# Two chained matmuls of an expert layer: the order of their parts on the tensor engine

### What does this kernel compute?

```python
B, S, D, H, E, K = (8, 4096, 128, 512, 8, 2)
...
for e in range(E):
    h = jax.nn.relu(jnp.einsum('bsd,hd->bsh', x, W1[e]) + b1[e])
    y = jnp.einsum('bsh,dh->bsd', h, W2[e]) + b2[e]
    out = out + combine[..., e:e + 1] * y
```

### Which lines change?

PE works two blocks ahead in place of one, and takes turns: one chunk of the first matmul of block b+2, then one quarter of the second matmul of block b, four times. The two look-ups of a block's expert stand together at its head. Ahead of the loop the first matmul of two blocks is done. DVE's low halves follow the same order. The matmuls and their number are the same. `passes` issues the three matmuls of lines 334 to 336.

```diff
@@ -1125,14 +1125,14 @@
         def rounds(eng, step):
 
             for j in ring:
-                step(j, j, 0)
+                step(j, j, 0, j)
             with eng.Fori(1, NBLK // RING - 1) as i:
                 for j in ring:
-                    step(RING * i + j, j, i)
+                    step(RING * i + j, j, i, j)
             for j in ring:
-                step(NBLK - RING + j, j, NBLK // RING - 1)
-
-        last = lambda b: isinstance(b, int) and b == NBLK - 1
+                step(NBLK - RING + j, j, NBLK // RING - 1, j)
+
+        AHEAD = 2
         block = ctx.enter_context(nc.Block())
 
         @block.sync
@@ -1172,40 +1172,51 @@
 
         @block.tensor
         def _(pe):
-            def up(b, j, e, i):
-                pe.wait_ge(x_loaded[j], 16 * (i + 1))
-                for c in range(CH):
-                    wait_from(pe, h_f32, 4 * b + c - 3)
-                    passes(pe, HB[c][:, :], lambda s: W1[:, s, bass.ds(e * HID + c * P, P)],
-                           lambda s: xT[j][:, s, :], True, True).then_inc(h_ps, 1)
-
-            def down(b, j, e):
+            def who(b):
+                return pe.value_load(owner[0:1, bass.ds(b, 1)], min_val=0, max_val=E - 1)
+
+            def up_c(b, j, e, i, c):
+                if c == 0:
+                    pe.wait_ge(x_loaded[j], 16 * (i + 1))
+                wait_from(pe, h_f32, 4 * b + c - 3)
+                passes(pe, HB[c][:, :], lambda s: W1[:, s, bass.ds(e * HID + c * P, P)],
+                       lambda s: xT[j][:, s, :], True, True).then_inc(h_ps, 1)
+
+            def open_y(b, j, v, e):
                 wait_from(pe, y_sb, b - RING + 1)
                 rows = b2rows[:, m, bass.ds(e * P, P)].rearrange("k (o d) -> k o d", o=1).to_broadcast([2, GT, P])
                 pe.matmul(YB[j][:, :].rearrange("p (q d) -> p q d", q=GT), k["ones16"][:, :], rows,
                           start=True, stop=False, skip_group_check=True)
-                pe.wait_ge(h_lo, 4 * b + 4)
+
+            def down_q(b, j, v, e, q):
+                o = YB[j][:, q * P:(q + 1) * P]
+                for c in range(CH):
+                    t = passes(pe, o, lambda s: hs[j][:, s, c, q * P:(q + 1) * P],
+                               lambda s: W2[:, s, bass.ds(e * HID + c * P, P)], False, c == CH - 1)
+                return t
+
+            for b in range(AHEAD):
+                e = who(b)
+                for c in range(CH):
+                    up_c(b, b, e, 0, c)
+
+            def step(b, j, i, v):
+                more = not isinstance(b, int) or b + AHEAD < NBLK
+                ahead = who(b + AHEAD) if more else None
+                e = who(b)
                 for q in range(GT):
-                    o = YB[j][:, q * P:(q + 1) * P]
-                    for c in range(CH):
-                        t = passes(pe, o, lambda s: hs[j][:, s, c, q * P:(q + 1) * P],
-                                   lambda s: W2[:, s, bass.ds(e * HID + c * P, P)], False, c == CH - 1)
+                    if more:
+                        up_c(b + AHEAD, (j + AHEAD) % RING, ahead, i + (j + AHEAD) // RING, q)
+                    if q == 0:
+                        open_y(b, j, v, e)
+                        pe.wait_ge(h_lo, 4 * b + 4)
+                    t = down_q(b, j, v, e, q)
                 t.then_inc(y_ps, 1)
-
-            def who(b):
-                return pe.value_load(owner[0:1, bass.ds(b, 1)], min_val=0, max_val=E - 1)
-
-            up(0, 0, who(0), 0)
-
-            def step(b, j, i):
-                if not last(b):
-                    up(b + 1, (j + 1) % RING, who(b + 1), i + (j + 1) // RING)
-                down(b, j, who(b))
             rounds(pe, step)
 
         @block.scalar
         def _(act):
-            def step(b, j, i):
+            def step(b, j, i, v):
                 e = act.value_load(owner[0:1, bass.ds(b, 1)], min_val=0, max_val=E - 1)
                 wait_from(act, y_ps, b - RING + 1)
 
@@ -1233,13 +1244,14 @@
                 dve.scalar_tensor_tensor(out=hs[j][:, 1, c, :], in0=hf[c][:, :], scalar=AS, in1=hs[j][:, 0, c, :],
                                          op0=ALU.mult, op1=ALU.subtract).then_inc(h_lo, 1)
 
-            for c in range(CH):
-                lo(0, 0, c)
-
-            def step(b, j, i):
+            for b in range(AHEAD):
                 for c in range(CH):
-                    if not last(b):
-                        lo(b + 1, (j + 1) % RING, c)
+                    lo(b, b, c)
+
+            def step(b, j, i, v):
+                for c in range(CH):
+                    if not isinstance(b, int) or b + AHEAD < NBLK:
+                        lo(b + AHEAD, (j + AHEAD) % RING, c)
                 dve.wait_ge(tagged[j], 16 * (i + 1))
                 dve.wait_ge(y_ps, b + 1)
                 wait_from(dve, y_stored[j], 16 * GT * i)
```

### What does the profiler show before the change?

How to read it: one execution, slowest core, us unless ns; L and a number is a source line. 1 busy time by engine, 2 the same in 40 slices (tenths; PEclk the granted TensorE clock), 3 DMA queues, 4 the chain that set the end, 5 groups by cost and what they waited for, 6 DMA issues and landing times. The chain is left out here.

```text
span 1779.2 us, 27656 instructions
## 1 busy us (share of the span) xinstructions
PE 970.6 (55%) x7976; PEld 573.6 (32%) x7977; DVE 915.0 (51%) x2424; ACT 721.4 (41%) x1215; POOL 782.1 (44%) x764
## 2 busy tenths in 40 slices
PE   1079999944140018888883555553000079888860
PEld 1034444423140005554552233222000045555540
DVE  5968787788731005554542666665200035554534
ACT  0268878844140016665662233232000056665630
POOL 2412222222487744565564222221577735656550
PEclk8589999975555559998996555555555589999985
DMA  6084000000443123332331111100311143333309
GB/s 165 0 298 171 1 0 0 0 1 0 128 145 116 52 58 64 68 75 60 64 65 31 49 37 36 35 12 1 129 54 52 51 65 69 71 69 69 67 16 283
DMA packets 207801, 121.38 MB, mean 68 GB/s; under 512 B 136912, under 2 KB 182098, under 8 KB 207480
## 3 DMA queue, kind: packets, MB, share of 16 engines
q1 hardware_dynamic: 179048, 80.45, 17.8%
q0 software_dynamic: 18176, 33.88, 5.8%
q10 hardware_dynamic: 10512, 6.29, 1.3%
HBM read 37.11 MB, written 66.72 MB: 58 GB/s over the span
## 5 line engine op out<-in xcount | busy, mean ns | idle before, releaser
L928 POOL DMA_INDIRECT slots<-ROWS,pos x256 | 266.9, 1043 | 103.9 <-issue 77.4
L1165 POOL DMA_INDIRECT results<-e2ys,e2label x156 | 172.8, 1108 | 138.0 <-DVE e2ys L1247 95.2
L1165 POOL DMA_INDIRECT results<-e1ys,e1label x156 | 170.8, 1095 | 141.9 <-DVE e1ys L1247 101.2
L1215 ACT ACTIVATE e1hf<-bank,VT 128x512 f32<-128x512 f32 x156 | 104.6, 687 | 220.1 <-PE bank L336 207.4
L1233 DVE SCALAR_TENSOR_TENSOR e1hs<-e1hf,e1hs 128x512 f16<-128x512 f32 x156 | 104.9, 693 | 171.7 <-ACT e1hs L1220 147.7
L1233 DVE SCALAR_TENSOR_TENSOR e2hs<-e2hf,e2hs 128x512 f16<-128x512 f32 x156 | 105.0, 694 | 164.5 <-issue 114.3
L334 PE MATMUL bank<-e2xT,W 128*128 128x512 f16 x156 | 64.5, 413 | 197.5 <-DMA e2xT<-slots 185.9
L699 POOL TENSOR_TENSOR a_Z<-a_Z,a_H 128x512 f32<-128x512 f32 x48 | 61.0, 1272 | 220.1 <-ACT a_Z L596 220.1
L1215 ACT ACTIVATE e2hf<-bank,VT 128x512 f32<-128x512 f32 x156 | 104.3, 687 | 105.7 <-PE bank L336 81.8
L334 PE MATMUL bank<-e1xT,W 128*128 128x512 f16 x156 | 66.2, 425 | 140.0 <-DMA e1xT<-slots 131.3
L334 PE MATMUL bank<-W,e2hs 128*128 x624 | 114.4, 224 | 9.4 <-issue 8.3
(11 more groups left out here) (296 smaller groups left out, 2882.9 us busy)
## 6 DMA issues: line engine op xcount, KB each, us to landing
slots<-W SPq DMA_DIRECT2D x78, 260.0 KB, 4.0
c_G<-results SPq DMA_DIRECT2D x32, 256.0 KB, 3.2
d_G<-results SPq DMA_DIRECT2D x32, 256.0 KB, 6.2
w_stage<-in_L_ffn_W_dram SPq DMA_DIRECT2D x2, 2048.0 KB
slots<-ROWS,pos POOLq DMA_INDIRECT x256
kept<-w_OUT SPq DMA_DIRECT2D x4, 1024.0 KB
W<-kept SPq DMA_DIRECT2D x2, 2048.0 KB
out_dram<-X ACTq DMA_DIRECT2D x16, 256.0 KB, 6.0
```

The lines of the kernel that those rows point to most:

```text
L928: pool.indirect_dma_start(out=slots, out_offset=bass.IndirectOffsetOnAxis(ap=k["pos"][:, c, t:t + 1], axis=0), in_=k["ROWS32"][:, t, :], i ...
L1165: pool.indirect_dma_start(out=k["results"][m], out_offset=bass.IndirectOffsetOnAxis(ap=label[:, GT * b + q, 0:1], axis=0), in_=ys[b % RING ...
L1215: act.activation(hf[c][:, :], HB[c][:, :], func, bias=VT[:, bass.ds(e * CH + b1_col + c, 1)], scale=1 / PS).then_inc(h_f32, 1)
```

### How long did it take before?

| | before |
|---|---|
| time, median of 3 runs | 1778.4 us (1771.34 to 1782.05) |
| the profiled execution: time, span | 1781.14 us, 1779.2 us |
| PE, DVE, ACT, POOL busy over the span | 55%, 51%, 41%, 44% |
| the bias matmul that opens a block's outputs (128x512, mean) | 386 ns |
| PE waiting for ACT or for DVE, 1480 to 1640 us | 0.3 us and 0.3 us, once each |
| PE idle ahead of the first matmuls of L334 on xT, 1480 to 1640 us, 21 blocks | 6.4 us |

### What happened to the run time?

Run time went up by 4.8%.

The changed kernel takes 1870.6 us, median of 10 runs, against 1780.2 us of before (also 10): the ratio is 1.0482, with an interval of 1.0434 to 1.0530. The ratio is taken from fast runs; three slower ones of the changed kernel, which its median includes, are left out of it. The profiled execution spans 1865.3 us against 1779.2, 86 us more. All but a few of them are in the two expert stages, from the first matmul on xT to the last short matmul: 294.8 and 293.2 us before, 334.0 and 334.2 us after, 80 us together.

What follows compares the result with a forecast made beforehand. PE was taken to bound the two expert stages. Covering half of the strings and half clock gains 64 us, the exposed second look-up costs 23: 41 us faster, 1738 us, with a range of 1675 to 1795 us.

Steps and rivals of the forecast that it cites:

- What bounds the stage: Two expert stages: PE sets the pace, busy 84% and 86%; a block takes 7.6 us, needs 5.7 at full clock.
- gaps and half clock: Expert stages, 5.8 us over the work per three-block iteration: 2.8 PE idle, about 0.9 at block heads; rest half clock.
- The cause of the strings: Second matmul: 48 short matmuls ask for two instructions each 0.055 us during a later block's transposing load; instructions come late.
- The remedy: Expert stages: long matmuls among short ones cover late instructions, saving half of 4.9 us an iteration over 26 iterations, 64 us.
- strongest rival: Strings follow the number of instructions fetched beside transposes, so they stay: about 1801 us; slower by over 1% had chance 0.20.
- The second look-up: Block's head: both register loads stand there, nothing hides the second; estimated 0.3 us, 78 times, 23 us lost.
- The distance of two blocks: Expert stages: a block more of distance removes waits that hardly exist; PE waited for ACT or DVE 0.6 us in 160.

### Why was the prediction wrong?

The forecast was 1738 us, 41 us faster, with 1675 to 1795 as its range; 1870.6 us were measured, 4.8% slower.

**The main cause.** Cutting a block's two matmuls into four alternating turns costs 47 us. Two blocks ahead without alternation the kernel took 1.009 times the time of before, with two turns per block 1.018, with four (and a single look-up at the head) 1.035. An estimated 7 of the 47 us are the look-up of block b, which three long matmuls hide less well than twelve: the gaps that follow it are 11 us against 4. Most of the cost is there only where GpSimd scatters rows: with plain stores in place of the scatters, the alternation adds 8 us to an expert stage and not 27. How a scatter holds PE back in steps of 0.7 us, and why turns make more of it, no run here shows.

**What bounds the stage: right.** PE sets the pace. The prediction put a block at 5.7 us of work at full clock in 7.6; by the distances of the matmuls' starts it is 427 us for 78 blocks, 5.5, since the bias matmul costs 0.26 us and not the 0.4 of its duration. With the scatters gone a stage of 39 blocks ran in 236 us, 6.1 us a block. The rest of the 7.6 us was gaps and half clock, as the prediction said, though their sizes were off: over both stages it had some 78 us for half clock and 49 for strings (3.0 and 1.9 us in each of 26 iterations), where the trace of before has 36 and 80. The distances are 0.055 us from one short matmul to the next at 2.4 GHz and 0.11 us at 1.2 GHz. They agree with the Trainium skill, "TensorE: Matmul & The Clock Gate", section "Wait — 56ns, not 53.3ns?", which gives about 56 ns from one matmul of 128 columns to the next at 2.4 GHz and 107 ns at 1.2 GHz.

**The cause of the strings: the step that failed first.** Strings are rows of gaps over 0.15 us inside a block, in which PE waits for nothing that the profile shows; the kernel before has 80 us of them. The prediction read them as late instructions, held up by the transposing load of a later block, since one stood beside them. Leaving out the loads changed the time by 0.2% and made the strings no shorter (86 us against 80). Writing PE's loop out, so that seven packets of instructions move where one did, changed the time by 0.3%, though the strings grew to 97 us. Putting plain stores in place of GpSimd's scatters took 36 of the 40 us of strings out of a stage and shortened it by 57 us. The scatters stand in the same timeline rows as the loads. GpSimd works in 57% of the stages and in 60% of the strings' time, which does not point at it. The DMA packets say more, and they lay in the trace of the kernel before: packets of the scatters' queue were under way in 19% of the stages and in 31% of the strings' time, those of the queue of the loads in 29% and 26%. It is a lean and no proof, but it goes the same way in the trace of the changed kernel (17% and 26%, against 25% and 27%). Whether instructions reach PE late in a string for some reason that goes with the scatters is open.

**The remedy: the step with the wrong sign.** Long matmuls between short ones were to cover half of the strings and of the half clock (the time that PE loses by running at 1.2 GHz), 64 us. In a string PE advances one step in 0.7 us whatever the matmul: in one of the changed kernel three long ones stood 0.70 and 0.72 us apart in place of 0.22, and over the kernel before the median step was 0.68 us for short and 0.70 for long matmuls. Long ones do not shorten the step, and the strings grew from 80 to 109 us, the cost of half clock from 36 to 71 us. The prediction's strongest rival said that strings would stay as they were; they grew, which no branch of it allowed for, and the measured time lies above the rival's 1801 us as well.

**The second look-up: right in mechanism and size, the size in part by luck.** It was put at 0.3 us a block, 23 us, by the gap that one look-up left. The gaps ahead of a block's first matmul grew by 24 us, 0.3 us a block. With that look-up alone moved behind the first chunk the kernel took 1842.9 us, a ratio lower by 0.0131, 23 us; there the gaps at the heads of the blocks fell by 33 us, and 10 came back at the look-up's new place. A look-up is dearer than the gap it leaves: its register load took 0.30 us (median of 156), and the second started 0.75 us after the first. The Trainium skill, "DMA: Bandwidth & Descriptors", section "Latency and other measured facts", puts the floor of a tensor_load at about 600 ns; the traced 0.30 us lies below that, and the measurement decides.

**The distance of two blocks: nearly right.** It was said to bring nothing, and it brought nothing; with two blocks ahead and no alternation the kernel took 1795.2 us, 0.9% or 16 us more than before, which the prediction did not have. The stages' lengths do not show where.

In sum, from the ratios of three kernels that lead from the one to the other: distance 16 us, alternation 47, second look-up 23; together 86 us.

### What carries over to other kernels?

A gap with no releaser asks first for a run that takes away each thing that is active beside it; the neighbour in the rows may be a bystander. Before filling a gap with longer instructions, look at one gap that already falls among long ones: if the long ones are spaced out as well, they do not shorten it. Keep run-time look-ups apart, each behind matmuls that outlast it, and where matmuls are spread over scatters from GpSimd, try turns of a whole block before finer ones.

### What did the runs show of the hardware that was not expected?

- In stages with indirect scatters from GpSimd, PE at times advanced in steps of about 0.7 us, with nothing in the profile that it waited for. With plain stores from SyncE in their place such gaps were 4 us in a stage of 236 us; with the scatters 40 in 293. The plain stores moved more bytes per us, 84 GB/s against 63.
- PE's loop of three blocks is not loaded anew on each turn: one packet of instructions in 75 us, against seven with the loop written out. The Trainium skill, "Advanced Engine Details and Errata", section "ISA Cache", gives TensorE a larger instruction cache than the other engines. The trace agrees in that the loop stayed loaded; no run here shows the cache's size.
- The same PE work with finer turns ran longer at 1.2 GHz: 94 us of the stages with one turn per block, 92 with two, 160 with four. In the traces before and after each fall inside the stages came behind such gaps, 18 falls in the one and 34 in the other; with the gaps gone the granted clock was 0.99 with four turns too.
- The wait table put 5.1 us down to ACT that were gone when the second look-up was moved.
- A look-up's register load took 0.30 us on PE's sequencer, and two look-ups in a row started 0.75 us apart.
